# Six rounds of accumulating gathers moved behind the last weight split of a mixture of experts

### What is the reference?

```python
probs = softmax(xf @ gate_w.T)
routing_weights, selected = top_k(probs, 6)
combine = zeros((T, E)).at[arange(T)[:, None], selected].add(routing_weights)
gate_up = einsum('th,eoh->teo', xf, w1)             # 16 experts, H=512, 2*352 rows
act = silu_and_mul(gate_up)
moe_out = einsum('te,tei,ehi->th', combine, act, w2)
return x + moe_out + shared_out
```

### What does the change do?

In GpSimd's program the four rounds that followed the splits of experts 12, 13, 14 and 15, and the two behind them, become one loop behind the split of expert 15. The same 96 gathers are issued in the same order with the same waits.

```diff
@@ -1359,10 +1359,8 @@
                         pool.wait_ge(w_hi_pool, t - PIECES + 1)
                         pool.tensor_tensor(w_hl[1][:, e % 2, at], raw[:, c % 2, :],
                                            w_hl[0][:, e % 2, at].bitcast(F32), ALU.subtract).then_inc(w_ready, 1)
-                    if e >= E - 4:
-                        gather_add(e - (E - 4))
-                gather_add(4)
-                gather_add(5)
+                for k in range(TOPK):
+                    gather_add(k)
```

### Where does the old version spend its time?

How to read it: one execution, slowest core, us unless ns; L and a number is a source line. 1 busy time by engine, 2 the same in 40 slices (tenths; PEclk the granted TensorE clock), 3 DMA queues, 4 the chain that set the end, 5 groups by cost and what they waited for, 6 DMA issues and landing times. The chain is left out here.

```text
span 2329.2 us, 44231 instructions
## 1 busy us (share of the span) xinstructions
PE 2058.0 (88%) x12188; PEld 1847.4 (79%) x12189; DVE 1191.6 (51%) x2389; ACT 893.4 (38%) x2127; POOL 1049.2 (45%) x1364
## 2 busy tenths in 40 slices
PE   3999999999999999971565678999999999997788
PEld 2888888888888888861455577899999999986677
DVE  5555555555555555559999855333333333332222
ACT  4545545545545545533424211133333333332222
POOL 3333333333333333335545427645345334577785
PEclk9999999999999999985667789999999999999889
DMA  8544444444444444420212237844444434487789
GB/s 309 173 158 152 164 158 151 164 157 152 164 158 150 165 158 152 164 71 9 100 52 99 77 120 282 286 123 144 124 123 142 125 117 132 139 184 164 162 171 242
DMA packets 184499, 351.48 MB, mean 151 GB/s; under 512 B 21376, under 2 KB 74880, under 8 KB 184448
## 3 DMA queue, kind: packets, MB, share of 16 engines
q1 hardware_dynamic: 130976, 240.61, 31.7%
q0 software_dynamic: 21504, 51.13, 9.3%
q10 hardware_dynamic: 31968, 59.12, 7.7%
HBM read 206.60 MB, written 144.18 MB: 151 GB/s over the span
## 5 line engine op out<-in xcount | busy, mean ns | idle before, releaser
L1204 PE MATMUL bank<-w_hi,xT 128*128 x1776 | 478.2, 331 | 48.8 <-POOL w_lo L1360 38.5
L1204 PEld LDWEIGHTS bank<-w_hi,xT 128*128 128x128 f32 x1776 | 318.0, 189 | 68.9 <-issue 65.6
L674 DVE TENSOR_TENSOR hT<-bank,hT 128x384 fp32r<-128x384 f32 x143 | 79.6, 556 | 543.8 <-ACT hT L671 543.8
L411 PE MATMUL bank<-w_hi,xT 128*128 128x512 f32 x1024 | 350.0, 403 | 6.6 <-PEq L216 6.6
L584 POOL TENSOR_TENSOR rr<-rr,expo 128x4 f32<-128x4 f32 x128 | 128.9, 1007 | 391.7 <-DVE rr L524 391.7
L1204 PE MATMUL bank<-w_lo,xT 128*128 x888 | 287.9, 324 | 0.0
L411 PEld LDWEIGHTS bank<-w_hi,xT 128*128 128x128 f32 x1024 | 193.9, 189 | 47.6 <-issue 7.0
L1214 PE MATMUL bank<-w_hi,hT 128*128 x666 | 227.5, 396 | 2.1 <-DVE hT L674 2.1
L671 ACT ACTIVATE hT<-bank 128x384 fp32r<-128x384 f32 x143 | 70.2, 491 | 370.6 <-PE bank L664 370.2
L453 PE MATMUL bank<-w_hi,xT 128*128 128x256 f32 x1024 | 209.7, 288 | 0.0
L411 PE MATMUL bank<-w_lo,xT 128*128 128x512 f32 x512 | 202.6, 396 | 0.0
(11 more groups left out here) (204 smaller groups left out, 4691.9 us busy)
## 6 DMA issues: line engine op xcount, KB each, us to landing
xT<-xT_att SPq DMA_DIRECT2D x128, 512.0 KB, 3.5
raw<-in_weights SPq DMA_DIRECT2D x416, 136.0 KB, 2.5
xg<-aA SPq DMA_DIRECT2D x128, 264.0 KB, 3.5
yg<-aA SPq DMA_DIRECT2D x128, 256.0 KB, 3.8
xnB<-xg ACTq DMA_DIRECT2D x111, 264.0 KB, 2.9
xT<-xT_ffn SPq DMA_DIRECT2D x32, 512.0 KB, 4.5
yg<-a ACTq DMA_DIRECT2D x56, 256.0 KB, 2.3
yg<-e ACTq DMA_DIRECT2D x55, 256.0 KB, 2.3
```

The source lines that it names most:

```text
L411: last = pe.matmul(bank[par][:, :], xT[:, par, a, c * P:(c + 1) * P], w_hl[w][:, fw, c * 512:(c + 1) * 512], start=n == 0, stop=n == 11)
L674: dve.tensor_tensor(hT[:, 1, :], src[:, 0:IP], hT[:, 0, :].bitcast(F32), ALU.subtract).then_inc(hT_lo, 1)
L1204: last = pe.matmul(out_[:, 0:I], xT[:, par, a, c * P:(c + 1) * P], flat(w_hl[w])[:, bass.ds(at + (c * 2 * I + half_ * I), I)], start=n == ...
```

### How long did it take before?

| what | value |
|---|---|
| time, median of 3 runs | 2330.04 us (2327.83 to 2331.72) |
| the profiled execution | time 2331.02 us, span 2329.2 us |
| busy over the span: PE, DVE, ACT, POOL | 88%, 51%, 38%, 45% |
| matmuls in 2050 to 2100 us, and busy PE | 273, 47.07 us of 50 |
| rounds 0 to 5 start at | 2038.18, 2099.77, 2161.34, 2222.93, 2252.97, 2283.00 us |
| last group of matmuls on the chain | starts 2323.77 us, 2.37 us long |

### What was expected?

GpSimd's serial chain was to set the end: last split 2174 us, 1.1 to the first gather, 180 of issues to 2355, landing at 2360, some 5 for store and end, 1.8 from span to time: 2367 us (2355 to 2378).

### Did it help?

Change in run time: +1.4%.

The changed kernel takes 2362.48 us (median of 6 runs, 2357.16 to 2364.75), the kernel before 2329.76 us in the same comparison. The ratio is 1.0136, 95% interval 1.0122 to 1.0150: it is slower by 32.7 us. The profiled execution took 2362.91 us, with a span of 2361.2 us, 32.0 us longer than the span before.

The account below looks back on a forecast made before the run.

Parts of the forecast that it names:

- That TensorE would be freed of its waits for splits, and it would not matter: At the kernel's end: TensorE gains some 45 us, finishes near 2280 us and no longer sets the end.
- When the last split ends: Expert 15's split on GpSimd ends at about 2174 us, 45 to 50 us earlier than 2221.8 us.
- 180 us for the six rounds, at an unchanged pace: Behind the last split: GpSimd issues one gather every 1.87 us, so all 96 take 180 us, to 2355 us.
- 1.45 us a gather: Strongest opposing case: gather pace falls from 1.87 us when TensorE's traffic ends, giving about 2325 us; faster overall 0.03.
- 10 us from the last issue's end to the end of the kernel: Behind the last issue, ending 2355 us: last gather lands at 2360, store and end some 5 us, span 2365 us.
- The forecast's other account of the difference: Whole kernel: GpSimd's three extra rounds (90 us) less earlier start (47 us); TensorE's tail formerly ended 14 us behind GpSimd's.

### Why was the prediction right?

**The main cause.** The kernel became slower because all 96 gathers, which GpSimd issues one every 1.85 to 1.87 us, now stand behind its last weight split: 180 us of issues from 2171 to 2351 us, and TensorE's work, by then the last expert's 15 blocks, covers only the first 101 us of them. Before, three of the six rounds stood in GpSimd's program ahead of that point. With one round put back behind the split of expert 12 the kernel took 2336.4 us in place of 2362.5 us, and with three rounds left out it took 2284.0 us, where TensorE sets the end.

**That TensorE would be freed of its waits for splits, and it would not matter.** Right. Its last result was copied out at 2272.4 us in place of 2326.2 us, 53.7 us earlier; the forecast was 45 to 50 us, to an end near 2280 us. By the first block of the last expert TensorE was 50.8 us ahead of the kernel before, of which 1.4 us lay between the two executions long before the first gather. So 49.4 us came from the splits, within the forecast: 38.5 us of waits for splits were gone, and the rest were matmuls that had run at a lower clock behind such waits and blocks that had been slower beside the gathers; these two were not measured apart. The other 3.0 us came in the last 15 blocks. The forecast had put them at nothing, as it counted this tail at its old length. In the kernel before, output stores began at 2290.3 us beside TensorE's last blocks, and three of these took 9.1, 9.2 and 7.5 us against 6.6, 7.0 and 6.3 us in the changed kernel, which issues no output store before 2327 us (the others of the 15 had been 2.8 us faster before); with three rounds left out the stores begin at 2236.7 us and three late blocks again took 8.7, 9.2 and 10.7 us. The runs tie the slower blocks to that overlap; how the stores slow them was not tested. The miss changed nothing, because TensorE no longer set the end.

**When the last split ends.** Forecast 2174 us, measured 2170.2 us. The split took 29.8 us (2140.4 to 2170.2 us) where the row of before, taken just behind a round of gathers, had given 31.5 us; the rest is that TensorE freed the buffer some 2 us earlier than the forecast implied, 1.4 us of it the difference between the executions. This is the whole of the 4 us by which the span was over-forecast.

**180 us for the six rounds, at an unchanged pace.** Right: 2171.4 to 2350.8 us is 179.5 us. It was the step on which the direction hung, since at 1.45 us a gather the kernel would have stayed near its old time. The pace had been read from rows in which TensorE was always at work, so that it would not fall when TensorE stops was an assumption. It held: behind TensorE's end the first gathers of the last two rounds stood 30.0 us apart, like those before. With half of the bytes in each gather the DMA share fell from 0.94 to 0.52 and each round still took 30.0 us, so the pace is GpSimd's own and not that of the DMA engines.

**10 us from the last issue's end to the end of the kernel** (6.5 us to land from its start, 5 us by estimate for the store and the end). Right: 2361.2 - 2350.8 = 10.4 us. The forecast's other account of the difference, 90 us of rounds less 47 us of earlier start less the 14 us by which TensorE used to end behind GpSimd, gives 29 us and not 36 us. It leaves out that only 3.1 us stood behind TensorE's last group before (2329.2 - 2326.1), where 10.4 us stand behind the last gather's issue now. With these 7 us the two agree.

The sum, 2365 us of span against 2361.2 us and 2367 us of time against 2362.5 us, held because the one engine that sets the end runs a chain of steps whose lengths the profile before already showed.

### What carries over to other kernels?

When one engine both prepares operands for the critical engine and has a tail of its own, moving the tail's work out of the way frees the critical engine, but the moved work must fit under what is left of it: compare the engine's remaining serial work with the other's remaining time at the point where the work is put. Here 180 us stood against some 100 us. The gaps of 18.3, 16.5 and 9.4 us on GpSimd between the splits are what is free; a round of 30 us in the first of them made TensorE wait 1.35 us at that split and put it back by some 3.8 us in all, and the kernel became 26 us faster.

### What did the runs show of the hardware?

- A DMA share of 0.94 did not mean that the DMA engines set the pace: with half of the bytes it was 0.52 at the same 30.0 us for a round. The Trainium skill, "Perfetto Trace Analysis", section "What 'DMA-bound' means", sets being bound by the DMA engines apart from being bound by the issuing engine's descriptor work; by the rows here this tail is of the second kind.
- The issue of a gather took 1531 to 1644 ns, median 1549 ns, in the kernel before, the changed kernel and the one with half of the bytes alike: neither the traffic beside it nor the bytes moved it.
- A piece "DMA" of the chain of waits is the time that the transfer was under way and not idle time of the engine that needed it. The kernel before has a piece of 8.07 us for the load of a block's rows at 2291.65 us, and TensorE was busy 8.37 us of the 10 us from 2290 to 2300 us; its own row shows a wait of 0.26 us for that load.
- Halving the bytes of the gathers left GpSimd's pace as it was, but TensorE's last blocks ended some 6 us earlier beside them.
- Idle times of the same length came with different clocks. With three rounds left out, the group of twelve matmuls behind an idle time of 2.12 us took 3.29 us, and the last nine, behind 2.05 us, took 3.75 us; the clock was granted at 0.92 from 2250 us on. In the kernel before, the same groups behind 2.11 and 2.05 us took 2.26 and 2.37 us at a granted clock of 0.99. Why the clock fell in one and not in the other stays open.
